# Sixty-four bytes of padding between the loaded and the streamed F32R operands of a graph and expert kernel

**Profile.** How to read it: one execution, slowest core, us unless ns; L and a number is a source line. 1 busy time by engine, 2 the same in 40 slices (tenths; PEclk the granted TensorE clock), 3 DMA queues, 4 the chain that set the end, 5 groups by cost and what they waited for, 6 DMA issues and landing times. The chain is left out here.

```text
span 1382.0 us, 20548 instructions
## 1 busy us (share of the span) xinstructions
PE 1157.5 (84%) x7299; PEld 895.0 (65%) x7299; DVE 1032.0 (75%) x1832; ACT 873.9 (63%) x1096; POOL 413.4 (30%) x463
## 2 busy tenths in 40 slices
PE   6999997479999992559999996899964399999991
PEld 5999996279999992424344442443322199999991
DVE  7478778668888884616688889877688578888884
ACT  4555545156666663289999999599941166666651
POOL 3522220223333334003212120435321323334424
PEclk9999998589999996789999999999985599999996
DMA  6221200288887744203333333168721388888735
GB/s 156 44 47 32 46 16 8 74 302 276 283 281 255 265 154 137 83 30 142 132 152 152 138 136 152 65 256 289 283 81 54 105 288 274 274 279 268 239 125 190
DMA packets 116474, 226.80 MB, mean 164 GB/s; under 512 B 15128, under 2 KB 88496, under 8 KB 107952
## 3 DMA queue, kind: packets, MB, share of 16 engines
q1 hardware_dynamic: 105872, 196.26, 41.2%
q0 software_dynamic: 9792, 28.85, 7.9%
q10 hardware_dynamic: 736, 0.80, 0.2%
HBM read 182.03 MB, written 52.23 MB: 170 GB/s over the span
## 5 line engine op out<-in xcount | busy, mean ns | idle before, releaser
L1001 ACT ACTIVATE hid_m<-ps_xn_m,b_sb 128x256 f32<-128x256 f32 (+1 forms) x384 | 143.9, 435 | 152.0 <-PE ps_xn_m L1264 103.7
L1555 ACT ACTIVATE edge<-f,f_half 128x2048 f32<-128x2048 f32 x96 | 186.3, 1987 | 2.2 <-DVE xnT L1749 2.1
L1262 PE MATMUL ps_y_m<-w_hi_m,hid_hi_m 128*128 128x256 f32 x624 | 182.5, 293 | 0.0
L1264 PE MATMUL ps_y_m<-w_hi_m,hid_lo_m 128*128 128x256 f32 x624 | 176.4, 283 | 0.0
L1263 PE MATMUL ps_y_m<-w_lo_m,hid_hi_m 128*128 128x256 f32 x624 | 176.4, 283 | 0.0
L1560 ACT ACTIVATE edge<-edge 128x4096 f32<-128x4096 f32 x48 | 173.1, 3607 | 0.5
L1192 POOL DMA_INDIRECT results<-res_m,row_of x78 | 79.6, 1020 | 301.4 <-DVE res_m L1143 292.3
L977 ACT ACTIVATE w_hi_m<-xnT 128x1024 fp32r<-128x1024 f32 x96 | 101.8, 1060 | 61.9 <-DMA xnT<-in_L_ffn_W 24.5
L1262 PE MATMUL ps_xn_m<-rows_hi_m,w_hi_m 128*128 128x256 f32 x480 | 136.9, 285 | 0.0
L1486 PE MATMUL ps_att<-x,near 128*128 128x512 f32 x256 | 118.8, 603 | 20.8 <-DVE x L1670 18.3
L1264 PE MATMUL ps_xn_m<-rows_hi_m,w_lo_m 128*128 128x256 f32 x480 | 135.8, 283 | 0.0
(11 more groups left out here) (316 smaller groups left out, 2808.8 us busy)
## 6 DMA issues: line engine op xcount, KB each, us to landing
kept_dram<-x SPq DMA_DIRECT2D x32, 1024.0 KB, 3.9
x<-kept_dram SPq DMA_DIRECT2D x32, 1024.0 KB, 4.8
xn<-in_L_ffn_w SPq DMA_DIRECT2D x24, 1024.0 KB, 5.3
xnT<-in_L_ffn_w SPq DMA_DIRECT2D x24, 1024.0 KB, 7.0
xn<-in_L_ffn_W SPq DMA_DIRECT2D x24, 1024.0 KB, 5.2
xnT<-in_L_ffn_W SPq DMA_DIRECT2D x24, 1024.0 KB, 7.4
adj_b<-in_adj POOLq DMA_DIRECT2D x16, 512.0 KB, 5.0
got_m<-results SPq DMA_DIRECT2D x16, 512.0 KB, 7.5
```

What stands on the lines that cost most here:

```text
L1001: s.activation(hid[:, m, 0:cols], ps_h[:, m, 0:cols], ACT.Relu, bias=b1_sb[:, b % 2, m:m + 1]).then_inc(hid_full, 1)
L1262: nc.tensor.matmul(out, w_hi, x_hi, start=start, stop=False)
L1264: return nc.tensor.matmul(out, w_lo, x_hi, start=False, stop=stop)
L1555: s.activation(g.edge[:, n % RING, :], g.f1[:, h, :], ACT.Tanh, scale=0.5, bias=g.f2_half[:, j, h:h + 1]).then_inc(done, 1)
```

**Starting point.**

- median of 3 runs: 1385.42 us (1384.13 to 1388.09)
- profiled execution, its own time: 1383.71 us
- its span: 1382.0 us
- PE busy: 1157.5 us (84%), 7299 matmuls
- DVE, ACT, POOL busy: 1032.0, 873.9, 413.4 us
- mean granted clock of TensorE: 0.921
- 300 to 360 us (experts of layer 0): PE 60.00 busy of 60.00, clock 1.00, DVE 50.45, ACT 39.82
- 360 to 600 us (experts, then second network): PE 199.35 of 240.00, clock 0.91
- 1060 to 1340 us (experts of layer 1): PE 249.86 of 280.00, clock 0.93
- 60 to 140 us (first network): PE 77.29 of 80.00, clock 1.00

**Reference program.**

```python
def layer0(x, adj):                                  # x 2048 x 256, adj 2048 x 2048
    h = x @ W_sa
    e = jnp.where(adj != 0, jnp.exp(-leaky_relu(s_left[:, None] + s_right[None, :], 0.01)), 0.0)
    x_a = e / (jnp.sum(e, axis=1, keepdims=True) + 1e-05) @ h
    x_b = adj @ (x @ W_gcnb) + b_gcnb
    return sigmoid(attn_a * x_a + attn_b * x_b)      # attn_a, attn_b: sigmoids of adj @ x and x

def experts(x):                                      # 8 experts, w1 256 x 1024, w2 1024 x 256
    for e in range(8):
        h = relu(x @ w1[e] + b1[e])
        out = out + ce[..., None] * (h @ w2[e] + b2[e])   # ce: weight of expert e, 0 unless it is in the top 2
```

**Change tried.** Two tiles of 16 words that nothing reads or writes are allocated: one in the first network between the parts of h and the parts of e (the mask lies behind them too), one in the experts between the split weights and the tiles of rows, hidden values and results. Everything behind a padding tile lies 64 bytes further. No instruction, size or wait is changed.

```diff
@@ first network @@
         h_hi, h_lo = sb("h_hi", [P, NT, W], F32R), sb("h_lo", [P, NT, W], F32R)
+        sb("apart0", [P, 16])
         e_lo = sb("e_lo", [P, RING, QW], F32R)
         e_hi = sb("e_hi", [P, RING, QW], F32R)
         mask = sb("mask", [P, MASKS, NT, P], F32R)
@@ experts (used by both layers) @@
         w1_hi, w1_lo = sb("w1_hi", [P, KC, F], F32R), sb("w1_lo", [P, KC, F], F32R)
         w2_hi, w2_lo = sb("w2_hi", [P, FT, D], F32R), sb("w2_lo", [P, FT, D], F32R)
+        sb("apart", [P, 16])
         rows = sb("rows", [P, 2, BT, D])
         rows_hi, rows_lo = sb("rows_hi", [P, 2, KC, BLK], F32R), sb("rows_lo", [P, 2, KC, BLK], F32R)
```

**Predicted.** TensorE was taken as the bound, with no work removed: 3312 expert matmuls x 1.0 ns is 3.3 us, less some returned as waits or lower clock, 3 us, and nothing for the first network; 1382.4 us, range 1375 to 1387.

**Outcome.** Faster: a run takes 0.83% less time than it did.

The changed kernel takes 1374.57 us (1374.31 to 1377.18, 6 runs) against 1386.33 us (1384.13 to 1389.72, 6 runs) for the kernel before, run beside it: a ratio of 0.9917, 95% interval 0.9901 to 0.9934, or 11.5 us less (9.1 to 13.7). Instructions, packets and bytes are the same.

The account below looks back on a forecast made before the run.

Parts of the forecast that it names:

- TensorE bounds the experts: Experts' dense blocks: TensorE busy in all 60.00 us from 300 to 360, so a shorter matmul step shortens the kernel.
- at most 13 ns a matmul could be won: Experts' 3312 matmuls: 120.0 ns against 107 ns at full 2.4 GHz, 43 us in all if every loss were read collisions.
- already test every distance: First network: rows j = 0 to 15, 8 bytes apart, cover all places modulo 128; none gives anything like 107 ns.
- the term of 1.0 ns a matmul: Experts: step falls from 120.0 to about 119.0 ns; 3312 x 1.0 ns is 3.3 us, 3 us after some returns.
- the sweep: First network's rows j = 0 to 15, 8 bytes further each: 121.5 ns at j = 4 and 5, 119.0 at j = 8.
- The network's padding only turns the circle: First network: padding only shifts which row meets which place modulo 128; nothing was counted for it.
- The way to a gain larger than expected: Experts: operands at multiples of 64 bytes behave unlike the first network's rows; a third of 13 ns gives 1371 us; no separate chance.
- The way to slower: Experts: the shift brings 121.5 ns a matmul, 3312 x 1.5 ns or 5 us more, 1390.4 us; slower by over 0.3%: 0.07.
- the sweep's bad place: First network's rows j = 4 and 5: 20 steps in 2.43 us, 121.5 ns for 258 columns.

**Why the prediction was wrong.**

3 us were predicted, to 1382.4 us and not below 1375, and 11.5 us came (9.1 to 13.7), to 1374.57 us. The direction was right, and so was the way on which a shorter step reaches the end; the size of the step's change was wrong. The main cause of the 11.5 us: in the kernel before, the two operands of each F32R matmul of the experts start at the same place modulo 128 bytes, and a matmul of 256 columns takes 120.0 ns of a dense chain; with them 64 bytes apart it takes 113.3 or 117.7 ns. Mean steps (from one matmul's start to the next one's) of 119.65 ns in the output products and 119.95 in the hidden products became 116.22 and 116.68. That is 1774 x 3.43 ns and 1424 x 3.27 ns, 10.7 us, at a place where TensorE hardly waits. That the relation between the two operands does it is shown: with the output products' operands alone set apart, those fell to 115.66 ns while the hidden products stayed at 119.98 ns in the same blocks, and with all tiles moved by 64 bytes and nothing apart the time was 1.0001 of before (0.9989 to 1.0013).

- **TensorE bounds the experts, so a shorter step goes into the end almost one to one.** Right. The sum of the steps gives 10.7 us, the two expert stages are 9.6 us shorter, the whole span 9.4; the medians' 11.5 us hold besides that the profiled execution of the kernel before was one of its faster ones, 2.6 us below its median. What came back is the 1.1 us by which the long steps at the joints of blocks grew. The weight loads show part of it: in both kernels they stand idle at the same 17 places ahead of output products, 2.3 us before and 3.2 us after, and after the change the profile names VectorE's rests as what ended most of it. The first line is of the kernel before, the second of the changed one:

```profile
L1262 PEld LDWEIGHTS ps_y_m<-w_hi_m,hid_hi_m 128*128 128x128 f32 x624 | 119.3, 191 | 2.3 <-issue 0.2
L1264 PEld LDWEIGHTS ps_y_m<-w_hi_m,hid_hi_m 128*128 128x128 f32 x624 | 117.4, 188 | 3.2 <-DVE hid_lo_m L1130 2.4
```

- **The change removes no work and acts only through the step; at most 13 ns a matmul could be won, what 120.0 ns stand above 256 columns at 2.4 GHz.** Right. A quarter of the 13 ns was won. At the best level, 113.3 ns, half of it is.
- **The first network's rows, each 8 bytes further, already test every distance, and none of them is good; so 1.0 ns is the most to expect in the experts.** This is the step that failed: the term of 1.0 ns a matmul, taken from two stretches of the first network, was 3.3 ns in the experts. Two things were wrong with it. First, that network's streams start at multiples of 8 bytes and are 258 columns long, and in the experts each of these comes with the loss of most of the gain: with rows that start 8 bytes further the hidden products took 119.25 ns instead of 117.58, and with 258 columns the output products took 119.94 instead of 116.46, both with the 64 bytes of padding in place. Second, three rows were read, in 20 and 10 steps, as if they told the price of every distance. The trace before holds all sixteen. In the products of the mask the mean step by row runs from 116.3 ns (j = 14) to 125.0 (j = 13), and all sixteen chains repeat it; here one of them, j = 13, 14 and 15, 0.25 us for two matmuls and then 0.23:

```profile
155.84 0.28 PE L354 MATMUL ps_gnn<-conv_hi,mask 128*128 128x258 f32 x1
...
156.09 0.28 PE L354 MATMUL ps_gnn<-conv_hi,mask 128*128 128x258 f32 x1
...
156.32 0.29 PE L354 MATMUL ps_gnn<-conv_hi,mask 128*128 128x258 f32 x1
```

All seven kernels without the network's padding show these two rows at 116.2 to 116.4 and 124.7 to 125.0 ns; in the changed kernel they take 119.9 and 121.6. So the layout moves single rows by 4 and 5 ns there too, and it does so in a fixed pattern. Whether j = 14 lies at a good distance or only makes up for the slow row ahead of it can't be told, because such a chain passes from one distance to the next; its mean is 120.3 ns. The experts stay at one distance: 91% of their hidden steps and 82% of their output steps are 120 ns. What a chain takes that stays at a better distance, the sweep could not show.
- **The network's padding only turns the circle and gives nothing.** Right that it gives nothing: the step there is 120.28 ns before and 120.62 after, 0.4 us more in all. It is not a mere turn: 64 bytes are eight rows, and what j = 13 and 14 took before, 125.0 and 116.3 ns, does not come back at j = 5 and 6, which take 117.6 and 122.2. With the experts' padding alone the kernel took 0.9941 of before (0.9924 to 0.9957), with both 0.9917 (0.9901 to 0.9934). Whether the 2 to 3 us between them belong to the network's padding is open; in the traces 1.7 us of them lie in the experts, whose tiles lie alike in both, and where more chains run at 113 ns.
- **The way to a gain larger than expected: multiples of 64 bytes may behave unlike the sweep, and a third of 13 ns would give 1371 us.** This is what happened, at a quarter of the 13 ns. It was named, with 1371 us as its price, and then left out of the range.
- **The way to slower, 121.5 ns as in the sweep's bad place.** It came nowhere near: no padding tried raised a mean step of the experts above 120.0 ns.

The Trainium skill, SBUF — State Buffer, section "Who interferes with whom", gives TensorE two read ports, one for the moving operand and one for the weight load, as independent. The Trainium skill, TensorE: Matmul & The Clock Gate, says in its section "Step-by-step: what each phase is for" that loading the next weights does not steal read bandwidth from the running matmul. By these two the padding would change nothing. For F32R the runs differ: the place of the loaded operand against the streamed one was changed, and the step moved between 120.0 and 113.3 ns. The measurement decides: for F32R the relation of the two operands counts. That the two reads themselves meet, or that bandwidth is what is lost, is not shown.

By the Trainium skill, TensorE: Matmul & The Clock Gate, section "Back-to-back issue gap", an isolated matmul of 256 columns would take 256/2.4 + 2.5, 109 ns, an estimate from that page. The best chains here, 113.3 ns, stand 4 ns above it.

What stays open: what the two reads share that makes the distance matter, which was not measured by itself; what decides whether a chain 64 bytes apart runs at 113.3 or at 117.7 ns (the same kernel shows both, each kept through a chain of some 46 steps); whether the streams that start 8 bytes off lose by their start or by their distance; and whether another distance than 32, 64, 128 or 192 would hold the lower level always. Nor was each distance tried on both kinds of product: 32 only on the hidden products, 192 only on the output products.

**What to carry to other kernels.**

Where a dense chain of matmuls bounds a stage, count the distance of successive starts rather than the records' lengths, and compare it with columns over the clock. If it stands above that and repeats one number, look at where the loaded and the streamed operand start relative to each other: 64 bytes of unused words between them gave 3% of the step here, 32 bytes about as much where they were tried. A measurement of a layout effect did not carry over here to chains with another alignment of starts and another stream length. And before a stretch of some steps is taken as the price of a place, take all places, and see whether other chains repeat it.

**What the runs showed of the hardware.**

- The step of F32R matmuls of 256 columns by the distance of their operands, taken modulo 256 bytes: 120.0 ns at 0, 117.1 at 32, levels of 113.3 and 117.7 at 64, 118.7 to 118.9 at 128, 117.7 at 192; of these 32 was tried on the hidden products alone, 192 on the output products alone.
- At 64 bytes the same chain has two levels, and the share of each differs between kernels whose experts are laid out alike: 8 of 30 hidden chains at 113 ns with the network's padding, 2 of 30 without.
- In the first network, where each row of the stream starts 8 bytes further, the step depends on the row and repeats from chain to chain: 125.0 ns at j = 13 and 116.3 at j = 14 in the products of the mask.
- The plain float32 matmuls of the single blocks did not react: their streamed rows moved by 64 bytes against the weights, and the step stayed at 111.6 ns (111.65 before, 111.57 after).
- Streams whose starts lie 8 bytes off (119.25 ns) or that are 258 columns long (119.94 ns) vary from step to step, mostly between 114 and 128 ns, and lose most of the gain.
